# A decoder kernel: in the second 16-head attention the scores are computed twice, the second time transposed

### Which function is being tuned?

```python
    # L1 cross attention: 16 heads of 16
    q, k, v = x @ Wq.T, context @ Wk.T, context @ Wv.T
    scores = jnp.einsum('bhqd,bhkd->bhqk', q, k) * SCALE
    scores = jnp.where(causal[None, None, :, :], scores, -jnp.inf)
    probs = jax.nn.softmax(scores, axis=-1)
    y = jnp.einsum('bhqk,bhkd->bhqd', probs, v)
    x = layernorm(x + y @ Wo.T + bo)
    # L1 feed-forward: 16 experts, 4 of them per token, and 2 shared ones
    topk_idx, tw = _route(x, router_w, bias)
    combine = (jax.nn.one_hot(topk_idx, E) * tw[..., None]).sum(1)
    h, u = einsum('td,edf->etf', x, gate_w), einsum('td,edf->etf', x, up_w)
    y = jnp.einsum('etf,efd->etd', silu(h) * u, down_w)
    x = layernorm(x + einsum('td,te->td', y, combine) + silu(x @ sh_gate_w) * (x @ sh_up_w) @ sh_down_w)
```

### Which lines change?

In round 1 the exponentials are no longer transposed. The scores are computed first as before, now only for the maxima. GpSimd splits the maxima into three bfloat16 parts, TensorE turns them by one matmul, ScalarE copies the result, and TensorE computes the scores a second time with keys on the partitions, adding the negated maxima and the mask by bfloat16 matmuls. ScalarE's exponential of a whole bank then gives directly what the product with the values reads. Both sets of scores use six banks in a ring. VectorE no longer subtracts for the fourth group of heads. The output projection, the shared units and the first positions stand at other places of the order; the first lists and places are made on VectorE after the round. The results of the routed slots have 8 buffers instead of 4, with two semaphores instead of one for each buffer. No scatter to the tiles is issued within the round (6 before), and 17 instead of 10 are mixed with the scatters of the results, two per slot for the first seven slots.

```diff
-SR, YR, UR = 8, 4, 8
+SR, YR, UR = 8, 8, 8
-EARLY = 6
-MIXED = 10
+MIXED, PAIRED = 17, 7
...
+        ring = [bank[3], bank[4], bank[5], bank[6], bank[7], bank[2]]
...
+                def r_parts_(t):
+                    mx = d_mx[t.p].rearrange("p (r i) -> p r i", i=QH)
+                    rest = r_rest.rearrange("p (r i) -> p r i", i=QH)
+                    part = lambda x: r_parts.rearrange("p (r x) -> p r x", x=RS)[:, :, QH * x:QH * (x + 1)]
+                    wait(pool, r_max, t, 2 * NQ)
+                    wait(pool, r_mp, t, 1, back=1)
+                    pool.tensor_copy(part(0), mx).then_inc(r_part.sem, 1)
+                    wait(pool, r_part, t, 1)
+                    pool.tensor_tensor(rest, mx, part(0), ALU.subtract).then_inc(r_part.sem, 1)
+                    wait(pool, r_part, t, 2)
+                    pool.tensor_copy(part(1), rest).then_inc(r_part.sem, 1)
+                    wait(pool, r_part, t, 3)
+                    pool.tensor_tensor(part(2), rest, part(1), ALU.subtract).then_inc(r_part.sem, 1)
+
+                one, two = (lambda stage: stage if n == 0 else None), (lambda stage: None if n == 0 else stage)
...
+            def masked(o, moving, which):
+
+                at = 0
+                for i in range(NQ):
+                    own = slice(RS * i, RS * (i + 1))
+                    here = slice(RS * i, P) if which == 0 else slice(0, RS * (i + 1))
+                    wide = here.stop - here.start
+                    for r in range(NQ):
+                        part = slice(RS * r, RS * (r + 1))
+                        m = pe.matmul(o(r)[own].rearrange("p (a b) -> p a b", a=QH)[:, :, here], unit_bf[part],
+                                      moving[part, at:at + wide].unsqueeze(1).to_broadcast([RS, QH, wide]),
+                                      start=False, stop=True)
+                        if i == NQ - 1:
+                            m.then_inc((r_sp, r_tp)[which].sem, 1)
...
+            def r_first_(t):
+                wait(pe, d_kxc.again(1), t, KC)
+                wait(pe, d_qkc.again(1), t, 4)
+                if t.b == 0:
+                    wait(pe, r_exp, t, DIRECT, back=1)
+                if t.b == 1:
+                    wait_end(pe, d_vc)
+                    wait(pe, d_y.again(0), turn(B - 2), 1)
+                    wait(pe, d_pTc.again(0), turn(B - 1), NQ)
+                wait(pe, r_max, t, 2 * NQ, back=1)
+                wait(pe, r_exp, t, 2, back=2)
+                for k in range(KC):
+                    for r in range(NQ):
+                        part = slice(RS * r, RS * (r + 1))
+                        pe.matmul(first_bank(t, r)[:, k * D:(k + 1) * D], r_qT[t.b % 3][part, k, :],
+                                  r_kx[t.b % 3][part, k].rearrange("p a b -> p (a b)"), start=k == 0, stop=False)
+                masked(lambda r: first_bank(t, r), strips_bf, 0)
...
+            def r_turn_(t):
+                wait(pe, r_part, t, 4)
+                wait(pe, d_y.again(1), t, 1, back=2)
+                if t.b == 0:
+                    wait(pe, d_bk.again(0), turn(B - 1), 1)
+                pe.matmul(bank[0][:, 0:P], r_parts, r_ident, start=True, stop=True).then_inc(r_mp.sem, 1)
+
+            def r_second_(t):
+                wait(pe, r_mc, t, 1)
+                if t.b < B - 1:
+                    wait(pe, r_exp, t, NQ, back=1)
+                    wait(pe, r_max, turn(t.b + 1), 4)
+                else:
+                    wait(pe, r_exp, t, 2, back=1)
+                for k in range(KC):
+                    for i in range(2):
+                        at = slice((2 * k + i) * P, (2 * k + i + 1) * P)
+                        for r in range(NQ):
+                            part = slice(RS * r, RS * (r + 1))
+                            pe.matmul(second_bank(t, r)[:, at], r_kx[t.b % 3][part, k, i, :], r_qT[t.b % 3][part, k, :],
+                                      start=k + i == 0, stop=False)
+                for i in range(QH):
+                    for r in range(NQ):
+                        part = slice(RS * r, RS * (r + 1))
+                        pe.matmul(second_bank(t, r)[:, i * P:(i + 1) * P], folds_bf[part, i:i + 1].to_broadcast([RS, P]),
+                                  r_mT[t.p][part, :], start=False, stop=False)
+                masked(lambda r: second_bank(t, r), turned_bf, 1)
+
             rounds = []
             for n, round in enumerate((D_, E_)):
...
                 def d_pv_(t, n=n):
-                    wait(pe, d_bk.again(n), t, 1, back=1)
-                    wait(pe, d_vc if n == 0 else e_vc, t, 1)
-                    wait(pe, d_pTc.again(n), t, NQ)
+                    if n == 0:
+                        wait(pe, d_bk.again(0), t, 1, back=1)
+                        wait(pe, d_vc, t, 1)
+                        wait(pe, d_pTc.again(0), t, NQ)
+                    else:
+                        wait(pe, e_vc, t, 1)
+                        wait(pe, r_exp, t, NQ)
+                        if t.b < B - 1:
+                            wait(pe, r_mc, turn(t.b + 1), 1)
+                        else:
+                            wait(pe, d_y.again(1), t, 1, back=1)
                     for g in range(NQ):
                         for i in range(QH):
...
-                rounds.append([(d_pT_(0), 5), (d_proj_, 3), (last(h_fill_(1)), 6), (d_pT_(1), 5),
-                               (d_scores_, 4), (c_scatter_ if n == 0 else None, 0), (e_late_ if n == 0 else None, 0),
-                               (last(h_fill_(2, 3)), 7), (last(f_turn_), 7), (d_pT_(2), 5), (d_v_ if n == 0 else None, 3),
-                               (last(f_lg_), 7), (d_pT_(3), 5), (d_out_, 6), (d_turn_, 2), (d_pv_, 5), (last(f_first_pos_), 5),
-                               (last(h_fill_(0)), 5)])
+                one, two = (lambda stage: stage if n == 0 else None), (lambda stage: None if n == 0 else stage)
+                rounds.append([(one(d_pT_(0)), 5), (two(r_begin_), 4), (two(r_turn_), 5), (one(d_proj_), 3),
+                               (one(d_pT_(1)), 5), (one(d_scores_), 4), (one(c_scatter_), 0), (one(e_late_), 0),
+                               (one(d_pT_(2)), 5), (one(d_v_), 3), (one(d_pT_(3)), 5), (one(d_out_), 6),
+                               (one(d_turn_), 2), (one(d_pv_), 5),
+                               (two(d_pv_), 6), (two(d_proj_), 3), (two(r_second_), 5), (two(f_turn_), 7),
+                               (two(h_fill_(1)), 6), (two(d_out_), 6), (two(f_lg_), 7), (two(h_fill_(0)), 5),
+                               (two(h_fill_(2)), 6), (two(r_next_), 3), (two(d_turn_e_), 2),
+                               (two(f_first_pos_), 7), (two(h_fill_(3)), 7)])
             chained(pe, rounds)
 
...
+                def r_mc_(t):
+                    wait(act, r_mp, t, 1)
+                    wait(act, r_tp, t, NQ, back=2)
+                    act.copy(r_mT[t.p], bank[0][:, 0:P]).then_inc(r_mc.sem, 1)
+
+                def r_exp_(r):
+                    def stage(t):
+                        wait(act, r_tp, t, r + 1)
+                        wait(act, d_pv.again(1), t, 1, back=2)
+                        act.activation(d_pT[t.p][:, QH * r:QH * (r + 1), :],
+                                       second_bank(t, r)[:].rearrange("p (a b) -> p a b", a=QH), ACT.Exp, scale=-1.0)\
+                           .then_inc(r_exp.sem, 1)
+                    return stage
+
+                one, two = (lambda stage: stage if n == 0 else None), (lambda stage: None if n == 0 else stage)
...
-                rounds.append([(d_div_, 6), (None if n == 0 else f_first_half_, 6), (None if n == 0 else h_first_, 6),
-                               (d_max_(0), 4), (c_y_ if n == 0 else None, 0), (d_max_(1), 4),
-                               (c_bn_ if n == 0 else None, 0), (d_max_(2), 4), (c_aggr_ if n == 0 else None, 0),
-                               (d_y_, 6), (d_max_(3), 4), (d_vc_ if n == 0 else None, 3),
-                               (ln_final(round) if n == 0 else None, 6), (None if n == 0 else f_first_place_, 6)])
+                one, two = (lambda stage: stage if n == 0 else None), (lambda stage: None if n == 0 else stage)
+                top = d_max_ if n == 0 else r_max_
+                rounds.append([(one(d_div_), 6), (top(0), 4), (one(c_y_), 0), (top(1), 4),
+                               (one(c_bn_), 0), (two(d_div_), 6), (top(2), 4), (one(c_aggr_), 0), (one(d_y_), 6),
+                               (top(3), 4), (one(d_vc_), 3), (one(ln_final(round)), 6), (two(h_first_(0)), 6),
+                               (two(d_y_), 6), (two(f_first_half_), 6), (two(h_first_(1)), 6)])
             chained(dve, rounds)
 
...
+            dve.wait_ge(f_pos, 1)
+            f_place_(0)
+            f_lists_(0)
...
+                if i < PAIRED:
+                    f_scatter_(B * TOPK - MIXED + 2 * i)
+                    f_scatter_(B * TOPK - MIXED + 2 * i + 1)
+                elif i < MIXED - PAIRED:
```

(69 more changed lines are left out.)

141 lines of the change are left out of this document (80 added, 61 removed).

### What did one profiled run look like?

How to read it: one execution, slowest core, us unless ns; L and a number is a source line. 1 busy time by engine, 2 the same in 40 slices (tenths; PEclk the granted TensorE clock), 3 DMA queues, 4 the chain that set the end, 5 groups by cost and what they waited for, 6 DMA issues and landing times.

```text
span 866.8 us, 21106 instructions
## 1 busy us (share of the span) xinstructions
PE 800.6 (92%) x6394; PEld 649.5 (75%) x6395; DVE 535.9 (62%) x1574; ACT 499.7 (58%) x1333; POOL 469.8 (54%) x617
## 2 busy tenths in 40 slices
PE   6989789889998999998999978999999999999995
PEld 3656679766886888876777655556999999999963
DVE  4798647837225888878777899586333333333326
ACT  2556465344517888888888775211565655555524
POOL 4998446500035465633565543777876555555545
PEclk9999999998999999999999999999999999999999
DMA  9610011100039999990511101737667555555546
GB/s 330 214 65 6 13 56 45 31 7 19 25 95 320 300 315 336 286 304 28 238 40 38 38 2 37 263 132 266 166 122 119 90 99 91 96 93 97 95 90 238
DMA packets 86788, 113.63 MB, mean 131 GB/s; under 512 B 8241, under 2 KB 77745, under 8 KB 86193
## 3 DMA queue, kind: packets, MB, share of 16 engines
q1 hardware_dynamic: 71536, 90.62, 34.3%
q0 software_dynamic: 14448, 19.34, 13.3%
q10 hardware_dynamic: 720, 2.63, 0.8%
HBM read 48.53 MB, written 64.05 MB: 130 GB/s over the span
## 4 chain that ended last, share of the span: by engine, by line
PE 70%; DVE 10%; ACT 9%; issue 5%; POOL 4%; DMA 1%; DVEq 0%; ACTq 0%; SPq 0%; POOLq 0%
PE bank L1048 50%; PE bank L1533 5%; ACT arena L1892 4%; PE bank L1061 3%; PE bank L1506 3%; PE bank L1543 2%; ACT arena L1903 1%; DMA const<-in_const 1%; PE bank L1401 1%; POOL arena L876 1%; POOL arena L896 1%; DVE arena L2027 1%; PE bank L1170 1%; PE bank L1235 1%; DVE arena L2439 1%
## 5 line engine op out<-in xcount | busy, mean ns | idle before, releaser
L1048 PE MATMUL bank<-arena 128*128 128x256 f32 (+5 forms) x964 | 269.7, 415 | 14.5 <-ACT arena L1686 10.3
L1048 PEld LDWEIGHTS bank<-arena 128*128 128x128 f32 (+1 forms) x964 | 168.0, 191 | 73.7 <-issue 39.1
L1006 POOL DMA_INDIRECT ys<-arena x79 | 122.8, 1555 | 88.3 <-DVE arena L2558 71.2
L1048 PEld LDWEIGHTS bank<-arena,rows 128*128 128x128 f32 x1264 | 152.5, 191 | 6.3 <-issue 1.7
L1048 PE MATMUL bank<-arena,rows 128*128 128x128 f32 x1264 | 154.5, 275 | 0.5 <-ACT arena L1933 0.5
L1892 ACT ACTIVATE arena<-bank,arena 128x128 f32<-128x128 f32 x384 | 113.7, 420 | 5.7 <-DVE arena L2439 5.6
L1943 ACT COPY rows<-arena 128x1024 f32 x79 | 82.6, 1045 | 27.4 <-issue 27.4
L2547 DVE TENSOR_TENSOR arena<-arena,bank 128x256 f32<-128x256 f32 x79 | 33.3, 422 | 102.8 <-ACT arena L1928 102.8
L1903 ACT COPY arena<-bank 128x512 f32<-128x512 f32 x128 | 79.7, 623 | 21.1 <-PE bank L1533 20.2
L1533 PE MATMUL bank<-const,arena 128*128 128x128 f32 x512 | 80.5, 280 | 12.1 <-ACT arena L1903 9.4
L857 POOL TENSOR_TENSOR lr<-mv,const 128x1 f32<-128x1 f32 x48 | 9.1, 190 | 135.8 <-DVE mv L1979 135.7
(11 more groups left out here) (294 smaller groups left out, 1442.8 us busy)
## 6 DMA issues: line engine op xcount, KB each, us to landing
grid<-arena SPq DMA_DIRECT2D x1, 37264.0 KB, 131.6
arena<-in_f_w SPq DMA_DIRECT2D x18, 768.0 KB, 6.5
arena<-grid SPq DMA_DIRECT2D x79, 137.0 KB, 2.5
arena<-ys SPq DMA_DIRECT2D x8, 512.0 KB, 5.9
inT<-in_ctxT SPq DMA_DIRECT2D x30, 128.0 KB, 2.0
X<-in_x SPq DMA_DIRECT2D x1, 2048.0 KB, 15.7
arena<-in_c_w SPq DMA_DIRECT2D x2, 1024.0 KB, 6.2
ys<-arena SPq DMA_DIRECT2D x1, 2048.0 KB, 10.5
```

Of the source, the lines that this page charges most:

```text
L1006: pool.indirect_dma_start(ys, bass.IndirectOffsetOnAxis(ap=number, axis=0), s_y[t.ring(YR)], None, compute_op=ALU.add).then_inc(l_sy[t.rin ...
L1048: m = pe.matmul(o, lhs[k], rhs[k], start=k == 0, stop=k == n - 1)
```

### How fast was the old version?

| what | before |
|---|---|
| median of 3 runs | 866.92 us (865.77 to 867.87) |
| profiled execution, its own time | 868.59 us |
| its span | 866.8 us |
| TensorE matmuls busy | 800.6 us, 92% |
| VectorE busy | 535.9 us, 62% |
| ScalarE busy | 499.7 us, 58% |
| GpSimd busy | 469.8 us, 54% |
| transposes of scores, both rounds (L1533) | 512, 80.5 us busy |
| scatters to the tiles (L950, GpSimd) | 64, mean 993 ns |
| scatters of the results (L1006, GpSimd) | 79, mean 1555 ns |
| chain that ended last, share of TensorE | 70% |

### What happened to the run time?

The edit cost 0.65% of the run time.

The change made the kernel slower: 872.49 us as the median of 4 runs (871.62 to 874.99), beside 867.39 us (865.77 to 869.08) for the kernel before. The ratio is 1.0065, 95% interval 1.0048 to 1.0082. The profiled execution took 871.62 us with a span of 869.8 us, the fastest of its four. The traces therefore show 3.0 us of the 5.1 us between the medians.

What follows compares the result with a forecast made beforehand. TensorE was taken to set the pace in the second attention for ten items, with VectorE filled by routing from 500 us. Terms of +3, -3, -4 and +1 us summed to -3 us: 864.0 us, range 855 to 873.

Steps and rivals of the forecast that it cites:

- Scores twice instead of transposes: Second attention: 2.4 to 2.8 us of new TensorE work per item against 2.4 removed; +3 us over ten items.
- The stretch in which VectorE routes: Second half, from 500 us: the subtraction leaves VectorE and the first lists move behind the round; -3 us.
- Shared units in the gaps: While the last attention items run out, the shared units now stand in the gaps; -4 us.
- The scatters: Later start; 47 fit beside shared units, two per slot delay GpSimd some 12 us, eight buffers just enough; +1 us.
- The strongest way to slower: Second scores' weight loads and turned-maxima stall add 0.6 us per item over sixteen; late scatters stall first slots; about 873 us.

### Why was the prediction wrong?

**The main cause.** The kernel became slower because GpSimd's scatters of the tokens to their experts' tiles now end too late for TensorE. The changed kernel took 872.49 us with all scatters and 863.19 us with the 17 that it mixes with the result scatters left out, 9.3 us less. The kernel before lost nothing to them: 867.37 us with the same 17 left out, 867.0 us (timed beside it) and 867.4 us with all. The change therefore gained 4.2 us on TensorE (867.37 - 863.19) and lost 9.3 us to GpSimd, 5.1 us in all.

**Scores twice instead of transposes: the work right, the term of +3 us not.** The prediction said 2.4 to 2.8 us of new TensorE work per item for 2.4 us of old, or up to 0.4 us more per item. The trace shows 2.57 us of new work. Two misses cancel in it: the second scores took 1.00 us, below the estimate of 1.1 to 1.5, and the turning of the maxima 0.88 us, not 0.6. The old transposes held TensorE for 2.14 us by their starts, not 2.4, so the new work is 0.43 us longer. Yet the period is 7.96 us against 8.02, as the rest of an item took 0.49 us less. Of that, 0.21 us was TensorE's wait for ScalarE's copy ahead of the transposes, which the prediction had left out. So +3 us was forecast for this term, and it was nothing.

**The stretch in which VectorE routes: right in direction, larger in size.** Forecast were 3 us less, by taking work off VectorE. Four items took 32.0 us instead of 37.2 us, 5.2 us less, and TensorE's standing fell from 6.8 to 2.8 us. How much of it is due to the subtraction, to the lists or to the new order was not tested one by one.

**Shared units in the gaps: not as forecast.** Forecast were 4 us less. From the last item's first scores to the first slot the traces took 82.0 us (522.13 to 604.09) before and 83.4 us (515.98 to 599.38) after, 1.4 us more. TensorE stood for 6.4 us in it before and 6.3 us after, so the gaps as a whole did not get shorter. It was busy 1.6 us more, as in the new order the first scores come one stage earlier and more of an item's work stands behind them. What moving the shared units gave by itself the traces do not separate. Between the first scores of item 0 and the first slot the two traces took 206.7 us (397.35 to 604.09) and 203.0 us (396.43 to 599.38): 3.8 us less for attention, routing and shared units together. The prediction's three terms had given 3 us more, 3 us less and 4 us less, a sum of 4 us less. The sum came out right by luck, as each of its terms was off.

**The scatters: this step failed.** The prediction put it so: the scatters start later, 47 of them still fit beside the shared units, "two per slot delay GpSimd by some 12 us, for which eight buffers are just enough: +1 us". The measured term is +9.3 us. Its first parts held: the 47th scatter ends at 610.52 us, 0.3 us ahead of the first result scatter, and by the tenth result scatter GpSimd has lost 11.8 us on TensorE's rate (37.6 us from the first one, against nine slots of 2.87 us). What failed is "just enough". Three things were wrong in it. First, the eight result buffers are not what limits. The tile of slot i is loaded into the buffer of slot i - 8, and that load waits until the result scatter of slot i - 8 has landed; there were eight tile buffers before and after, and their number was never compared with the delay. TensorE's idle time in slots 12 to 14 is released by the load of the tile. TensorE's three waits for a tile and what follows them make up the stall. Second, the later start was named and not priced. GpSimd starts the stream 7.8 us later (549.77 against 541.94 us), with no scatter left to fill its wait within the round. In the kernel before, that part alone, no scatter within the round, cost 3.3 us (871.20 us). Third, whatever TensorE gains ahead of the slots shortens the same lead, the time from GpSimd's first scatter to TensorE's first slot: 62.2 us became 49.6 us. The slots stall by 8.6 us in the trace.

**The order in which they are mixed: not the cause.** With one scatter per slot instead of two the kernel took 872.70 us, the same. It is GpSimd's total up to the last scatter to the tiles that counts, some 100 us (549.77 to 651.26), whatever the order.

**The strongest way to slower** that the prediction named, at 873 us, had two parts. The late scatters did stall the slots, at slots 12 to 18. The other part, 0.6 us more per item in the attention, did not occur, so that 873 us lies so close to the measured time is luck too: half of its reasons came true, at several times their forecast size. The stall was not worked out slot by slot. From the rows of the kernel before it could have been estimated: a mixed slot with two scatters is 1.56 + 2 x 0.99 us and three gaps of 0.3 us on GpSimd, 4.4 us against 2.87 us on TensorE, so seven such slots lose 11 us, and a ring of eight tiles gives 23 us less the time that the slot itself, the landing of its scatter and the load take.

**What stays open.** When the places were moved earlier, the first scatter came 5.6 us earlier and the kernel gained only 2.6 us (872.49 to 869.89). GpSimd's wait of 1.79 us for the first result accounts for a part, and TensorE's first slot, 1.3 us earlier, for another. Of the 5.1 us between the medians the profiled executions show 3.0; the other executions of the changed kernel were 0.7 to 3.4 us slower than the profiled one, and where they spent it is not shown.

In the changed kernel the granted clock stayed at 1.00 through the whole stall, so none of its loss is clock. With 8 scatters left out it was 0.77 of full in the 5 us after a stretch in which TensorE was busy for 2.93 of 5 us, and then 1.00 again. The Trainium skill, TensorE: Matmul & The Clock Gate, section "What's actually happening", says that the clock falls to half when TensorE has been too little busy and that work releases it. The trace with 8 scatters left out agrees. Why the changed kernel, whose TensorE stood for 1.44 and 0.71 us around the turn of slot 14, kept the full clock is not shown.

### What carries over to other kernels?

When an engine off the path feeds the next stage by a serial stream, write down its lead: when the stream starts, when the consumer starts, and when each item is needed. A gain on the critical engine takes from that lead as much as a later start does. Where two rings hang together (tiles in, results out), more buffers on one of them buy nothing if the other one's release waits for the same transfer. And the order of a mixed queue matters less than its sum up to the last item that someone waits for.

### What did the runs show of the hardware that was not expected?

Matmuls on 32 rows, issued in turn to the four groups of rows, follow one another fast, though each of their weight loads takes as long as a full-height one. The 32 instructions of the second scores (16 float32 matmuls, 32 rows, 128 columns of weights, 128 moving) started within 1.00 us, 31 ns each. Their weight loads take 186 ns each, against 191 ns in the full-height products of this kernel (128 rows, same columns), which start one matmul instruction every 0.11 us. So the loads of the narrow ones overlap: 32 times 186 ns is 6.0 us.

The result scatter, which adds to what is there, lands late. In the changed kernel's transfers between 640 and 665 us (median us from issue to landing):

```profile
arena<-grid SPq DMA_DIRECT2D x8, 137.0 KB, 2.5
...
ys<-arena POOLq DMA_INDIRECT x5, 3.8
```

With the load behind it, 6.3 us pass from the issue of a result scatter until the freed tile buffer is full again, more than two slots of TensorE. The Trainium skill, DMA: Bandwidth & Descriptors, section "Anatomy of one DMA — SWDGE (gpsimd) path", gives about 2.0 us plus the bytes over 436 GB/s. For the 128 KB of a result an estimate by that page is 2.3 us; the trace has 3.8 us, and the measurement decides.
